# Four edits in one kernel of four mixture-of-experts layers: earlier scans and a TensorE residual in layer 0, layer 2 in plain fp32 with seven weight slots, and expert numbers kept in registers

## The chip, the cores and the metric

One core of a Trainium2 chip runs the whole program. The metric is the device time of one execution in microseconds. TensorE (PE) multiplies matrices, VectorE (DVE), ScalarE (ACT) and GpSimd (POOL) work element by element, and SyncE (SP) only issues DMAs here. Each engine runs its own list of instructions in order, and semaphores join the lists.

## The reference, cut to what matters

`x` is (4, 256, 256): four sequences, 256 tokens, 256 channels, so N = 1024 tokens. `kv` is one more array of that shape, used as key and as value in every layer. Each layer gates `x` with a forward and a backward decayed sum over time and passes the result through a mixture of experts, and adds that to `x`:

```python
def cond(x, kv, w, u, time_emb):                  # per channel, over time t
    tf = sigmoid(sum(time_emb))
    decay = exp(-exp(w)) * (0.5 + 0.5 * tf)
    ek = exp(min(kv, 30)); ekv = ek * kv
    nf, df = forward scan of ekv and of ek: a = a * decay + ekv_t, b = b * decay + ek_t
    nb, db = the same scans backward
    euk = exp(min(u + kv, 30))
    num, den = nf + nb - ekv + euk * kv, df + db - ek + euk
    return sigmoid(x) * num / max(den, 1e-8) * (0.8 + 0.2 * tf)

x = x + top2 of 8 experts: gate * (y @ We + be)                     # layer 0
x = x + top2 of 8 experts with a capacity: silu(y @ Wg) * (y @ Wu) @ Wd     # layer 1
x = x + top2 of 8 experts plus a shared one: gelu(y @ w1 + b1) @ w2 + b2    # layer 2
x = x + top4 of 60 experts plus a shared one                        # layer 3
```

## The kernel before, in words

Channels lie on the partitions. `xT`, `yT` and `mix` are [128, 2, 1024]: two chunks of channels, 1024 tokens. Where tokens are halved, `h` names the half (512 tokens), `c` the chunk, and `quarter(tile, c, h)` one 128x512 block.

**Scans.** There are eight segments (`SEGS`), one for a chunk and a sequence. For each, DVE does `forward` (two scans of 256 columns, line 1146), ACT does `scale` (line 758), DVE does `backward` (two scans, line 1157) and, once the present terms are in, `quotient` (lines 1171, 1175, 1177). In layer 0 PE adds the present terms through an identity (`add_terms`, line 464), from `eukv`, which POOL makes segment by segment (`present`, line 983). In layers 1 to 3 POOL adds them (`sums`, lines 991 to 996). Layer 0's scans run alone at the start; those of layer 1 run beside layer 0's experts, and so on.

**Start.** SP issues `cond`, `wu`, `ident`, both halves of `kv`, `x`, and then the constants. DVE bounds both halves of `kv` (line 1111), makes the decays, `ekv` of chunk 0 (line 1137) and the first exponents (line 1116); POOL makes `ekv` of chunk 1 (line 1025). Only then does `forward(0, 0, 0)` begin.

**Layers 0 to 2** loop over units `q`: one block of 128 hidden rows (or one expert, in layer 0) and one half of the tokens. `spread` (line 453) sends the gate of the unit over the partitions, into `ps_w`. Layer 0's matmuls (line 489) and the second matmuls of layers 1 and 2 (`down1`, line 530; `down2`, line 579) are plain fp32. The first matmuls of layers 1 and 2 (`gate1`, `up1`, `gate2`, line 505) are made of three fp32r products each: weights and input are both split into a high part (ACT: `split_1`, `split_2`, `input_hi`) and a low rest (POOL: `lo_1`, `lo_2`, `input_lo`). Layer 2 has 20 units; the first four (`SHARED2`) are those of the shared expert, which need no gate. Its weights arrive in a ring of three slots. All of a layer's results gather in PSUM in `ps_acc`, and DVE adds them to `xT` (`x_add`, line 1204); then ACT takes the sigmoid and DVE multiplies by `mix` (`y_mult`, line 1212).

**Routing.** PE makes the logits (line 428), DVE picks the top two (`route_top2`, lines 1217 to 1263) and splits the gates in three bf16 parts.

**Layer 3** sorts the tokens by expert into at most 91 tiles of 128 (`MAXTILES`). The number of the expert of each tile goes through DRAM into `te_row`. For each tile SP reads that number into a register (`value_load`, line 394) and issues three loads (lines 397 to 399, together 528 KB) into one of 14 slots (`RING`); from tile 14 on it first waits until the tile 14 places back has been used (`o_ps`, counted up at line 701). ACT and DVE split weights and tokens (lines 924, 926, 1481, 1484), PE multiplies (lines 670, 683, 691, 701), POOL writes the results back by an indirect DMA (line 1076).

Of the kernel before, what the change touches and what calls it, by code (L numbers as in the profile page):

```python
# [7 lines left out]
P = 128  # L8
# [38 lines left out]
AHEAD1 = 4  # L47
DOWNS = 8
SHARED2 = 4
# [13 lines left out]
def build(nc, t):  # L63
    xs = nc.dram_tensor("xs", (XTILES * P, XW), F32, kind="Internal").ap()
    y_out = nc.dram_tensor("y_out", (K3 * N, C), F32, kind="Internal").ap()
    with ExitStack() as ctx:
# [57 lines left out]
        y_hi = sb("y_hi", [P, KC, N], F32R)  # L124
        hid0 = work[:, :, :, :]
# [92 lines left out]
        tf_sum, tf_sig, tf_ready = sem("tf_sum"), sem("tf_sig"), sem("tf_ready")  # L218
        dec_act, dec_ready = sem("dec_act"), sem("dec_ready")
# [10 lines left out]
        bias_in, bias_split = sem("bias_in"), sem("bias_split")  # L230
# [4 lines left out]
        class Ffn:  # L235


            def __init__(self, name, chunks):
# [3 lines left out]
                self.w_in = [sem(f"{name}_w_in{n}") for n in range(3 if name == "f2" else 2)]  # L242
# [92 lines left out]
        def _(sp):  # L335
            sp.dma_start(cond[:, :, :], t["cond"].rearrange("b d -> (b d)").partition_broadcast(P)
                         .rearrange("p (b d) -> p b d", b=B)).then_inc(in_cond, 16)
            sp.dma_start(wu[:, :, :, :], t["wu"]).then_inc(in_w, 16)
            sp.dma_start(ident[:, :], t["ident"]).then_inc(in_ident, 16)
            for c in range(KC):  # L340
                sp.dma_start(kv[:, c, :], t["kvT"][:, c, :]).then_inc(in_kv[c], 16)
# [33 lines left out]
            for j in range(f2.n):  # L375
                if j >= 3:
                    sp.wait_ge(f2.h_used, f2.free(j - 3))
                row = FIRST2[j] * P
                sp.dma_start(wring2[:, j % 3, :], t["w_l2"][row:row + P, :]).then_inc(f2.w_in[j % 3], 16)
# [11 lines left out]
            def load_weights(j):  # L391

                r = j % RING
                e = sp.value_load(te_row[0:1, j:j + 1], min_val=0, max_val=E3 - 1)  # L394
# [24 lines left out]
        def _(pe):  # L419
# [20 lines left out]
            def add_bias(l, b, h, start):  # L440
# [3 lines left out]
                for c in range(KC):  # L444
                    for part in range(3):
                        mm(quarter(ps_acc, c, h), biasp[:, b, part, c * P:(c + 1) * P],
                           gT[:, h * HALF:(h + 1) * HALF], start=start and part == 0, stop=False)
# [19 lines left out]

            over_pairs(pe, SEGS, add_terms, last_peeled=True)
# [8 lines left out]
            add_bias(0, 0, 0, True)  # L477
            for q, (e, h) in enumerate(f0.order):
                if q == 1:
                    turn_gates(0, 1)  # L480
                    add_bias(0, 0, 1, True)
# [41 lines left out]
            def down1(q):  # L523

                j, h = f1.order[q]
                if h == 0:
                    pe.wait_ge(down_in[j % DOWNS], 16 * (j // DOWNS) + 16)
# [1073 lines left out]
```

## Time and profile before

| | us |
|---|---|
| three runs | 665.96, 665.74, 661.04 |
| median | 665.74 |
| the profiled execution: its own time | 662.79 |
| its span from first to last instruction | 661.0 |
| mean granted TensorE clock in the span | 0.942 of full speed |
| busy: PE, DVE, POOL, ACT | 571.9, 497.5, 297.5, 272.1 |
| DMA: moved in the span | 103.84 MB |

The span is the stretch that the profile shows; 1.8 us of the execution lie outside it. The three runs differ by 0.7%. Busy shares are means over stages with different limits, so each stage is read by itself.

### The profile page before, as it was taken

What the parts mean: (1) busy time and instruction counts of PE and PEld (TensorE: products, weight loads), DVE (VectorE), ACT (ScalarE), POOL (GpSimd) and SP (SyncE); (2) the same over time, 40 slices, a digit from 0 to 9 for tenths busy, and PEclk for the clock granted to TensorE, in tenths of its full rate; (3) what the DMA queues carried; (4) which work ended last, traced back from release to release, by engine and by line L of the source; (5) the groups of instructions that cost most, each with busy time, mean ns of one, the idle gap of its engine ahead of it and who ended that gap; (6) DMA issues with size and microseconds to landing.
All of it is one profiled execution on the core that took longest, in us unless ns stands there. A gap on an engine that the chain in (4) does not pass through costs nothing. (4 is left out here: it accounts for less than half of the span.)

```text
span 661.0 us, 9541 instructions
## 1 busy us (share of the span) xinstructions
PE 571.9 (87%) x2484; PEld 408.3 (62%) x2484; DVE 497.5 (75%) x983; ACT 272.1 (41%) x553; POOL 297.5 (45%) x253
## 2 busy tenths in 40 slices
PE   0656699988999999799979996999999999999970
PEld 0435334456566666455564445999999998887860
DVE  5999699977799976489978312788788876776727
ACT  4217100044122216323333121677777776665710
POOL 2990033241334424146410774377777764553520
PEclk9866799989999999899989998799999999999995
DMA  8991011121011010011030698599999999999344
GB/s 283 342 341 58 0 33 32 33 78 43 24 49 48 25 48 1 16 37 45 16 144 1 193 315 267 166 311 293 304 303 287 296 297 298 294 294 264 89 152 167
DMA packets 65084, 103.84 MB, mean 157 GB/s; under 512 B 10485, under 2 KB 37306, under 8 KB 64904
## 3 DMA queue, kind: packets, MB, share of 16 engines
q1 hardware_dynamic: 46616, 82.25, 41.1%
q10 hardware_dynamic: 12512, 12.44, 7.0%
q0 software_dynamic: 5904, 8.56, 4.1%
q8 instruction: 21, 0.34, 0.2%
q14 instruction: 31, 0.25, 0.1%
HBM read 81.18 MB, written 29.74 MB: 168 GB/s over the span
## 5 line engine op out<-in xcount | busy, mean ns | idle before, releaser
L1076 POOL DMA_INDIRECT y_out<-scanbuf,arena x91 | 133.0, 1462 | 96.6 <-ACT scanbuf L953 52.2
L1481 DVE TENSOR_TENSOR w_lo<-arena,w_hi 128x704 fp32r<-128x704 f32 x61 | 54.4, 892 | 34.8 <-ACT w_hi L924 34.8
L683 PE MATMUL ps_acc<-w_hi,xg_hi 128*128 128x352 f32 x182 | 67.6, 371 | 4.9 <-DVE w_lo L1481 3.3
L994 POOL TENSOR_TENSOR scanbuf<-scanbuf,now_n 128x256 f32<-128x256 f32 x24 | 22.6, 941 | 94.7 <-DVE scanbuf L1157 94.7
L683 PE MATMUL ps_acc<-w_hi,xg_lo 128*128 128x352 f32 x182 | 59.6, 328 | 0.0
L683 PE MATMUL ps_acc<-w_lo,xg_hi 128*128 128x352 f32 x182 | 59.4, 327 | 0.0
L489 PE MATMUL ps_acc<-work,wring 128*128 128x512 f32 x128 | 57.4, 592 | 0.0
L1175 DVE RECIPROCAL scanbuf<-scanbuf 128x256 f32<-128x256 f32 x32 | 56.1, 1753 | 1.1
L1146 DVE TENSOR_TENSOR_SCAN scanbuf<-decay,arena 128x256 f32<-128x256 f32 (+1 forms) x64 | 56.0, 916 | 0.3 <-issue 0.2
L924 ACT CAST w_hi<-arena 128x704 fp32r<-128x704 f32 x61 | 47.7, 782 | 14.2 <-DMA arena<-in_w 9.9
L758 ACT ACTIVATE scanbuf<-scanbuf,gain 128x510 f32<-128x510 f32 x32 | 22.7, 717 | 73.7 <-DVE scanbuf L1146 73.7
L1157 DVE TENSOR_TENSOR_SCAN scanbuf<-decay,scanbuf 128x256 f32<-128x256 f32 x64 | 43.2, 716 | 4.5 <-ACT scanbuf L758 4.5
L505 PE MATMUL ps_g<-y_hi,w_hi 128*128 128x512 f32 x84 | 40.6, 564 | 5.4 <-issue 3.2
L1070 POOL DMA_INDIRECT xs<-arena,slot_i x32 | 31.7, 991 | 28.8 <-DVE slot_i L1462 18.0
L804 ACT ACTIVATE work<-ps_g 128x512 f32<-128x512 f32 x22 | 13.2, 598 | 67.1 <-PE ps_g L505 67.0
L683 PEld LDWEIGHTS ps_acc<-w_hi,xg_hi 128*128 128x128 f32 x182 | 35.0, 192 | 9.1 <-DVE w_lo L1481 7.5
L670 PE MATMUL ps_acc<-ident,arena 128*128 128x128 f32 x182 | 35.4, 278 | 5.5 <-DMA arena<-xs 5.5
L489 PEld LDWEIGHTS ps_acc<-work,wring 128*128 128x128 f32 x128 | 24.1, 190 | 24.3 <-issue 23.4
L579 PE MATMUL ps_acc<-work,wring 128*128 128x512 f32 x80 | 38.4, 602 | 0.6 <-DVE work L1397 0.6
L1481 DVE TENSOR_TENSOR w_lo<-late,w_hi 128x704 fp32r<-128x704 f32 x30 | 26.8, 892 | 15.7 <-ACT w_hi L924 15.7
L1484 DVE TENSOR_TENSOR xg_lo<-ps_acc,xg_hi 128x256 fp32r<-128x256 f32 x91 | 37.9, 417 | 0.4 <-ACT xg_hi L926 0.4
L683 PEld LDWEIGHTS ps_acc<-w_lo,xg_hi 128*128 128x128 f32 x182 | 35.4, 195 | 0.0
(222 smaller groups left out, 1343.8 us busy)
## 6 DMA issues: line engine op xcount, KB each, us to landing
arena<-in_w SPq DMA_DIRECT2D x61, 352.0 KB
xs<-zrow SPq DMA_DIRECT2D x4, 3036.0 KB, 23.6
arena<-xs ACTq DMA_DIRECT2D x46, 264.0 KB, 8.4
late<-in_w SPq DMA_DIRECT2D x30, 352.0 KB
arena<-in_w SPq DMA_DIRECT2D x61, 160.0 KB
wring<-in_w_l SPq DMA_DIRECT2D x21, 256.0 KB, 2.7
late<-in_w SPq DMA_DIRECT2D x30, 160.0 KB
arena<-y_out SPq DMA_DIRECT2D x8, 512.0 KB, 6.6
```

Of the source, the lines that this page charges most:

```text
L489: last = mm(quarter(ps_acc, c, h), wring[:, e % 2, k * C + c * P:k * C + (c + 1) * P], hid0[:, q % 2, k, :], start=False, stop=(k == KC - ...
L505: last = mm(ps[:, :], w[:, j % 2, off + k * P:off + (k + 1) * P], quarter(y, k, h), start=(n == 0 and k == 0), stop=(n == 2 and k == KC - 1))
L579: last = mm(quarter(ps_acc, c, h), wring2[:, j % 3, C + c * P:C + (c + 1) * P], prod_h[:, q % 2, :], start=(j == 0), stop=(j == f2.n - 1))
L670: last = nc.tensor.transpose(xt_bank[r % 2][:, c * P:(c + 1) * P], xg[:, j % XRING, c * P:(c + 1) * P], ident[:, :])
L683: last = mm(gu_bank[r % 2], x, w, start=(c == 0 and n == 0), stop=(c == KC - 1 and n == 2))
L924: nc.scalar.copy(w13_hi[:, r % 2, :], w13[r]).then_inc(wt_hi, 1)
L1076: nc.gpsimd.indirect_dma_start(y_out, bass.IndirectOffsetOnAxis(ap=xg[:, j % XRING, C:C + 1].bitcast(I32), axis=0), o3[:, j % ORING, :], N ...
L1146: v.tensor_tensor_scan(fwd[:, par, side, :], dec, seg(src, s), 0.0, ALU.mult, ALU.add).then_inc(fwd_step, 1)
L1157: v.tensor_tensor_scan(both[:, par, side, ::-1], dec, fwd[:, par, side, ::-1], 0.0, ALU.mult, ALU.add).then_inc(back_step, 1)
L1175: v.reciprocal(rden[:, par, :], rden[:, par, :]).then_inc(m_step, 1)
L1481: v.tensor_tensor(w13_lo[:, r % 2, :], w13[r], w13_hi[:, r % 2, :].bitcast(F32), ALU.subtract).then_inc(wt_lo, 1)
L1484: v.tensor_tensor(xg_lo[:, r % 2, :], xt_bank[r % 2], xg_hi[:, r % 2, :].bitcast(F32), ALU.subtract).then_inc(xt_lo, 1)
```

## The change

It has four parts, in the order of the program.

1. Layer 0's start. The first half of `kv` is issued second instead of fourth. DVE bounds only that half before the first scan; the other half is bounded after it. The first exponents and `ekv` of chunk 1 are POOL's, in the order exponents, two present terms, `ekv`, the other present terms. ACT's exponentials are split by chunk and put between its first `scale`s. The splitting of layer 0's bias moves from DVE to POOL, and the decays of layers 2 and 3 and the token numbers move behind layer 1's first four units.
2. Layer 0's residual. PE writes `x` into `ps_acc` through the identity before anything else, so that `ps_acc` ends up holding the new `x`. ACT takes the sigmoid from PSUM, and copies `ps_acc` to `xT` between its first two `silu1`. Both `x_add(f0, ...)` of DVE go.
3. Layer 2 in plain fp32: `gate2` multiplies unsplit weights and unsplit `yT`; `split_2`, `lo_2` and layer 2's `input_hi` and `input_lo` go. The ring has seven slots, four of them in the space of layer 1's `wdown`. ACT makes gate sigmoids after `gelu2(0)` and after `gelu2(1)` instead of both after the second, and PE turns the gates before the third `down2` instead of after it.
4. Experts: after the loads of tiles 0 to 13 SP reads the numbers of tiles 14 to 37 (`KNOWN` = 24) into registers, and issues their loads from there.

```diff
+            sp.dma_start(kv[:, 0, :], t["kvT"][:, 0, :]).then_inc(in_kv[0], 16)
             sp.dma_start(wu[:, :, :, :], t["wu"]).then_inc(in_w, 16)
+            sp.dma_start(kv[:, 1, :], t["kvT"][:, 1, :]).then_inc(in_kv[1], 16)
             sp.dma_start(ident[:, :], t["ident"]).then_inc(in_ident, 16)
...
-                if j >= 3:
-                    sp.wait_ge(f2.h_used, f2.free(j - 3))
+                if j == 3:
+                    sp.wait_ge(f1.h_used, f1.free(DOWNS - 1))
+                elif j == 5:
+                    sp.wait_ge(f1.h_used, 2 * f1.n)
+                elif j >= RING2:
+                    sp.wait_ge(f2.h_used, f2.free(j - RING2))
...
             for j in range(RING):
-                load_weights(j)
+                load_weights(j, expert_of(j))
+            early_experts = [expert_of(j) for j in range(RING, RING + KNOWN)]
             for j in range(RING, MAXTILES):
-                load_weights(j)
+                load_weights(j, early_experts[j - RING] if j < RING + KNOWN else expert_of(j))
...
+            pe.wait_ge(in_x, 16)
+            for c in range(KC):
+                for h in range(2):
+                    mm(quarter(ps_acc, c, h), ident[:, :], quarter(xT, c, h), start=True, stop=False)
             over_pairs(pe, SEGS, add_terms, last_peeled=True)
...
-                project(f2, 2, ps_g, 0, q).then_inc(f2.g_done, 1)
+                j, h = f2.order[q]
+                if h == 0:
+                    pe.wait_ge(f2.w_in[j % RING2], 16 * (j // RING2) + 16)
+                if j == 0:
+                    pe.wait_ge(y_ready, 4 * 2 + 2 * h + 2)
+                for k in range(KC):
+                    last = mm(ps_g[:, :], ring2[j % RING2][:, k * P:(k + 1) * P], quarter(yT, k, h),
+                              start=(k == 0), stop=(k == KC - 1))
+                last.then_inc(f2.g_done, 1)
...
+            exp_ek(0)
+            exp_euk0(0)
...
             scale(0, 0, 0)
+            exp_ek(1)
             scale(0, 1, 1)
+            exp_euk0(1)
...
+            for h in range(2):
+                for c in range(KC):
+                    nc.scalar.copy(quarter(xT, c, h), quarter(ps_acc, c, h)).then_inc(x_upd, 1)
             silu1(1)
...
-            input_hi(2, 0)
-            split_2(0)
-            split_2(1)
             input_sigmoid(2, 1)
-            input_hi(2, 1)
             gelu2(0)
+            gate_sigmoid(4, 0)
             gelu2(1)
-            gate_sigmoid(4, 0)
             gate_sigmoid(5, 1)
...
+            exponent(0)
+            pool.wait_ge(euk_ready, 1)
+            for s in range(2):
+                present(s)
             pool.wait_ge(ek_ready, KC)
-            tt(ekv[:, last, :], ek[:, last, :], kv[:, last, :], ALU.mult).then_inc(ekv_ready, 1)
-            pool.wait_ge(euk_ready, 1)
-            for s in range(SEGS):
+            tt(ekv[:, 1, :], ek[:, 1, :], kv[:, 1, :], ALU.mult).then_inc(ekv_ready, 1)
+            for s in range(2, SEGS):
+                if s == B:
+                    pool.wait_ge(euk_ready, KC)
                 present(s)
             for l in range(1, LAYERS):
                 exponent(l)
+            split_bias()
...
-            for l in range(1, LAYERS):
-                decays(l)
+            decays(1)
             route_top2(0, 0, 2)
...
-                if q == 2 * f0.n - 1:
-                    x_add(f0, 0)
...
             for q in range(3, AHEAD1):
                 mult1(q)
+            for l in range(2, LAYERS):
+                decays(l)
+            link(v.tensor_scalar(token[:, :], tbl8[:, :], pcol[:, 0:1], None, ALU.add))
```

## Rows read from the trace of the kernel before

**Rows 1.** Stretches: us, busy (x instructions) of each engine, granted clock, DMA share, GB/s.

```profile
0.00:62.00 62.00, 25.79 (x70) 17.93 (x70) 52.91 (x76) 24.30 (x26) 36.38 (x26) 0.80 0.86 273
284.00:332.00 48.00, 47.47 (x157) 26.81 (x156) 46.74 (x61) 16.30 (x28) 23.74 (x25) 1.00 0.10 28
547.00:620.00 73.00, 68.64 (x400) 60.17 (x399) 51.48 (x114) 47.20 (x115) 33.45 (x29) 1.00 0.98 273
```

**Rows 2.** Timeline of the start: start us, us, engine, line, output<-input, [idle before].

```profile
6.59 0.69 DVE L1111 TENSOR_SCALAR arena<-arena 128x1024 f32<-128x1024 f32 x1 [2.39 <-DMA arena<-in_kvT]
...
10.14 2.33 POOL L1025 TENSOR_TENSOR arena<-arena 128x1024 f32<-128x1024 f32 x1 [7.52 <-ACT arena L740]
10.18 3.38 DVE L1137 TENSOR_TENSOR arena<-arena 128x1024 f32<-128x1024 f32 x1
...
14.92 2.43 DVE L1146 TENSOR_TENSOR_SCAN scanbuf<-decay,arena 128x256 f32<-128x256 f32 x4
19.58 2.03 DVE L1146 TENSOR_TENSOR_SCAN scanbuf<-decay,arena 128x256 f32<-128x256 f32 x2
23.66 0.39 DVE L1171 TENSOR_SCALAR scanbuf<-ps_g 128x256 f32<-128x256 f32 x1
```

**Rows 3.** Line 1001, POOL's exponents: ns min/median/max, first and last start us.

```profile
L1001 POOL TENSOR_SCALAR arena<-arena,wu x6: 3702/3704/4642, 25.0 to 44.9; 128x1024 f32<-128x1024 f32 x6
```

**Rows 4.** Timeline, end of layer 0's scans and its routing.

```profile
44.01 1.25 DVE L1157 TENSOR_TENSOR_SCAN scanbuf<-decay,scanbuf 128x256 f32<-128x256 f32 x2
60.90 3.55 PE L428 MATMUL ps_w<-routers,yT 128*128 128x8 f32 x16 [4.32 <-DVE yT L1212]
67.79 0.38 DVE L1217 MAX8 mx<-ps_w 128x8 f32<-128x8 f32 x4
71.07 0.39 DVE L1217 MAX8 mx<-ps_m 128x8 f32<-128x8 f32 x4
```

**Rows 5.** Timeline where layer 0 goes over to layer 1.

```profile
132.63 7.03 PE L489 MATMUL ps_acc<-work,wring 128*128 128x512 f32 x16
134.56 1.28 DVE L1204 TENSOR_TENSOR xT<-xT,ps_acc 128x512 f32<-128x512 f32 x2
143.57 1.19 PE L505 MATMUL ps_g<-y_hi,w_hi 128*128 128x512 f32 x2 [2.01 <-issue]
```

**Rows 6.** Timeline of PE at layer 2's start.

```profile
257.70 0.70 PE L505 MATMUL ps_g<-y_hi,w_hi 128*128 128x512 f32 x2 [1.23 <-issue]
269.47 0.93 PE L505 MATMUL ps_g<-y_hi,w_hi 128*128 128x512 f32 x2 [2.14 <-ACT work L814]
283.85 0.39 PE L453 MATMUL ps_w<-late 128*128 128x512 bf16 x1
```

**Rows 7.** Timeline of one unit of layer 2 on PE, and the last `spread`.

```profile
284.08 1.88 PE L579 MATMUL ps_acc<-work,wring 128*128 128x512 f32 x4
...
286.26 0.62 PE L505 MATMUL ps_g<-y_hi,w_lo 128*128 128x512 f32 x2
...
331.70 0.39 PE L453 MATMUL ps_w<-late 128*128 128x512 bf16 x1
```

**Rows 8.** Line 394 on SP, the reading of an expert number: ns min/median/max.

```profile
L394 SPq TENSOR_LOAD <-te_row x91: 427/515/982, 368.9 to 608.5; - x91
L394 SPq FUSED_REGOPS  x91: 152/152/181, 369.5 to 609.1; - x91
```

**Rows 9.** Timeline of SP: the last issue of tile 13 and the first of tile 14.

```profile
404.94 0.33 SPq L399 DMA_DIRECT2D arena<-in_w  x1
421.55 0.36 SPq L397 DMA_DIRECT2D arena<-in_w  x1
```

**Rows 10.** Two stretches of the expert stage, columns as in rows 1.

```profile
415.00:420.00 5.00, 5.00 (x21) 4.81 (x20) 3.23 (x7) 3.05 (x7) 0.00 (x0) 0.50 0.11 38
420.00:425.00 5.00, 5.00 (x32) 4.65 (x32) 3.27 (x9) 3.29 (x8) 1.75 (x2) 1.00 0.58 164
```

**Rows 11.** The chain that ended last: start us, us, what.

```profile
535.38 14.90 DMA arena<-in_w
```

More of the change, by code:

```diff
@@ L124, in build @@
         y_hi = sb("y_hi", [P, KC, N], F32R)
+        wpair = wdown[:, :, :].rearrange("p (s a) n -> p s (a n)", a=2)
+        ring2 = [wring2[:, n, :] for n in range(3)] + [wpair[:, n, :] for n in (2, 3, 0, 1)]
         hid0 = work[:, :, :, :]
@@ L446, in add_bias @@
                         mm(quarter(ps_acc, c, h), biasp[:, b, part, c * P:(c + 1) * P],
-                           gT[:, h * HALF:(h + 1) * HALF], start=start and part == 0, stop=False)
+                           gT[:, h * HALF:(h + 1) * HALF], start=False, stop=False)
             def spread(f, q, row, h, lead=0):
@@ L737, in _, with exp_ek, exp_euk0 @@
             fn(base_decay[:, :, :], ew[:, :, :], ACT.Exp, scale=-1.0).then_inc(dec_act, 1)
[L738 removed]
+            def exp_ek(c):
                 act.wait_ge(kmin, c + 1)
                 fn(ek[:, c, :], ek[:, c, :], ACT.Exp).then_inc(ek_ready, 1)
+            def exp_euk0(c):
+                act.wait_ge(ukmin, c + 1)
+                fn(euk[:, 0, c], euk[:, 0, c], ACT.Exp).then_inc(euk_ready, 1)
             def exp_euk(l):
[L743 removed]
+                act.wait_ge(ukmin, l + KC)
                 fn(euk[:, l], euk[:, l], ACT.Exp).then_inc(euk_ready, 1)
[L746 removed]
+            exp_ek(0)
+            exp_euk0(0)
             def input_sigmoid(l, h):
@@ L882, in _ @@
                 gelu2(q)
-                for j in range(4, f2.n):
-                    if q == f2.free(j - 2) - 1:
-                        split_2(j)
                 if q % 2 == 0 and q // 2 - 2 < SEGS:
@@ L1107, in _, with bounded @@
             v.tensor_reduce(tf[:, :], cond[:, :, :], AX.X, ALU.add).then_inc(tf_sum, 1)
-            for c in range(KC):
+            def bounded(c):
                 dve.wait_ge(in_kv[c], 16)
                 v.tensor_scalar(ek[:, c, :], kv[:, c, :], 30.0, None, ALU.min).then_inc(kmin, 1)
-            dve.wait_ge(in_w, 16)
-            def exponent(l):
-                for c in range(KC):
-                    ins = v.tensor_scalar(euk[:, l, c], kv[:, c], wu[:, 1, l, c:c + 1], 30.0, ALU.add, ALU.min)
-                ins.then_inc(ukmin, 1)
             def decays(l):
@@ L1129, in _ @@
             link(v.tensor_scalar(tfout[:, :], tf[:, :], 0.2, 0.8, ALU.mult, ALU.add))
+            for c in range(KC):
+                go(v.tensor_copy(tfout8[:, c * B:(c + 1) * B], tfout[:, :]))
+            bounded(0)
             dve.wait_ge(dec_act, 2)
             decays(0)
-            for c in range(KC):
-                go(v.tensor_copy(tfout8[:, c * B:(c + 1) * B], tfout[:, :]))
-            for c in range(KC - 1):
-                dve.wait_ge(ek_ready, c + 1)
-                link(v.tensor_tensor(ekv[:, c, :], ek[:, c, :], kv[:, c, :], ALU.mult))
-            exponent(0)
+            dve.wait_ge(ek_ready, 1)
+            link(v.tensor_tensor(ekv[:, 0, :], ek[:, 0, :], kv[:, 0, :], ALU.mult))
             def forward(l, s, par):
@@ L1288, in _ @@
             dve.wait_ge(in_const, 16 * 11)
-            link(v.tensor_scalar(token[:, :], tbl8[:, :], pcol[:, 0:1], None, ALU.add))
-            for k in range(K3):
-                v.tensor_scalar(tokidx[:, k, :], token[:, :], float(K3), float(k), ALU.mult, ALU.add).then_inc(tokidx_ready, 1)
-            dve.wait_ge(bias_in, 16 * 6)
-            split(biasp[:, :, 0], biasp[:, :, 1], biasp[:, :, 2], bias[:, :, :], biasr[:, :, :], bias_split)
-            for l in range(1, LAYERS):
-                decays(l)
+            decays(1)
             route_top2(0, 0, 2)
@@ L1367, in _ @@
                 mult1(q)
+            for l in range(2, LAYERS):
+                decays(l)
+            link(v.tensor_scalar(token[:, :], tbl8[:, :], pcol[:, 0:1], None, ALU.add))
+            for k in range(K3):
+                v.tensor_scalar(tokidx[:, k, :], token[:, :], float(K3), float(k), ALU.mult, ALU.add).then_inc(tokidx_ready, 1)
             forward(2, 0, 0)
```

95 lines of the change are left out of this document (47 added, 48 removed).

## The prediction

> **What bounds the kernel now.** I read the stretches first [rows 1]. Each says which engine has no idle time in it. In the first 62 us DVE is busy 52.9 and PE 25.8: the scans of layer 0 run alone, so whatever lets DVE begin them sooner counts in full. In layer 2 (284 to 332) PE is busy 47.5 of 48 and DVE 46.7, so both are full, and work added to PE there must show. In the expert stage (547 to 620) the DMA share is 0.98 and PE has idle time again: the weights come too late. The timelines then give the order of events around each edit, and the chain that ended last shows what the late tiles waited for: 14.90 us from SP's issue of a load to its landing [rows 11]. I take so long a landing, with the DMA engines full, as a backlog in the DMA engines and not as slow issuing.
>
> **Part 1, start of layer 0.** Before, the first half of `kv` is bounded at 6.59, `ekv` of chunk 0 takes DVE 3.38 us because POOL's `ekv` of chunk 1 (2.33 us) holds it back, DVE's exponents follow, and the first scan starts at 14.92 [rows 2]. After, `kv` goes out two issues sooner, each some 0.45 on SP, so the bound starts at about 5.65 and ends at 6.35. The exponential on ACT takes about 1.1 (from the first bound's end at 7.28 to POOL's start at 10.14 two of them and the second bound's 0.69 fit in), `ekv` about 1.05 (3.38 less 2.33), so the first scan starts near 8.7, with the small decays in between. That is 6.2 us sooner. Not all of it arrives. The exponents are POOL's now and cost 3.70 each [rows 3], against 0.7 each on DVE (two between 13.56 and 14.92). They start when both halves of `kv` are in, near 7.8, and end near 15.3. `scale(0, 0, 0)` is queued on ACT behind `exp_euk0(0)`, which waits for the first of them: 11.5, plus 1.1, plus 0.7, so DVE's first `backward` starts at 13.3 and has idled 1.4. The first present term comes at 16.3, and PE's sum follows, so the first `quotient` starts near 19 or 20, where it started at 23.66 [rows 2]. The eight scans after that are as long as before. What POOL's eight `present` and its `ekv` take from DVE now falls inside the busy stretch: a pair of scans beside `present` takes 2.03 [rows 2], one beside nothing 1.25 [rows 4]. I count 3.4 us won at the second `quotient`. The bias is split on POOL near 50 to 56, beside DVE's last scans; its two subtractions may lengthen two pairs by 0.6 each, so 1.2 is given back. Term: -2.2, from -4.5 to +2.5. The upper end is the case in which POOL's exponents hold `ekv` of chunk 0 back, below. The identity matmuls of `x` are eight PE instructions of 0.43 at full clock or 0.86 at half, some 5 us from 11 on, and PE was idle until 18.5: they are covered by the wait for the present term. Uncovered, they would cost up to 2 us at the first `quotient`; I count nothing.
>
> A rule speaks against this part. The only rows where DVE and POOL both multiply two SBUF inputs show DVE waiting for POOL to end (3.38 against 2.33); scans beside POOL's exponents, at 44.01 for one, are not lengthened [rows 2 to 4]. The Trainium skill, SBUF — State Buffer, section "SBUF: two separate sides", says that the port pair shared by both is an exclusive lock held for a whole instruction. By that, DVE's `ekv` and second bound would wait up to 3.7 us each for POOL's exponents. The scan at 44.01 disagrees with it, the multiplication at 10.18 agrees.
>
> **Routing of layer 0.** DVE finds the first maximum at 67.79, although PE began the logits at 60.90 and needed 3.55 for them, thus had them at 64.5. Between lie the token numbers, the bias split and three sets of decays [rows 4]. Only one set stays, and the maximum now waits for PE: 67.79 less 64.5 is 3.3. The second half starts at 71.07 and needs its own logits, which follow the first by 3.4; it moves by 3.2. Term: -3.2, from -3.5 to -2.5.
>
> **Part 2, layer 0 to layer 1.** `x_add` is 1.28 on DVE, ahead of the last `quotient` [rows 5]. It goes, so `y_mult(1, 0)` and the splitting of the input come 1.28 sooner; the router matmuls wait for PE itself, which is in its last 16 matmuls until 139.6 [rows 5]. `gate1(0)` at 143.57 waited for POOL's rest of the weights, which is queued behind `input_lo`. It gains what the input gains, about 1.0. ACT's four copies to `xT`, some 2.4 us, stand before `silu1(1)`, at a time when ACT waits for PE; covered. If not, they would delay the second unit by up to 1. Term: -1.0, from -1.3 to 0. The two sets of decays and the token numbers, 2.4 us on DVE, land before `forward(2, 0, 0)` and `weigh1(0)`, while PE has `gate1(4)` and `up1(4)` to do, 2.9 us. What sticks out is about +0.4, from 0 to +2.4.
>
> **Part 3, layer 2.** First the steady units. One call in plain fp32 is two PE instructions: `down2` makes two calls and shows four, in 1.88 with the last alone 0.59, so 0.43 each. An fp32r product takes 0.62 for two with the last alone 0.39, so 0.23 [rows 7]; sixteen in 7.03 give 0.43 too [rows 5]. Six products were 1.38; two calls are four instructions, 1.72. So PE's unit becomes 0.23 for `spread` and 8 x 0.43, together 3.67. Before, 14 units went from 283.85 to 331.70, 3.42 each [rows 6, 7], which is more than PE's own 3.34 since DVE was just as full. POOL's `lo_2` is gone, so DVE becomes the lighter of the two. Term: 14 x 0.25 = +3.5, from +2.5 to +5.
>
> Then the beginning. `gate2(0)` ran at 257.70, after the splitting; at 269.47 PE waited for ACT's switch between gelu and sigmoid; up to the sixth unit, at 283.85, it waited once more for weights of the ring of three [rows 6]. I lay the new order out: logits end at 256.3, `gate2(0)` to 258.0, gelu to 258.8, gate sigmoids to 260.5, gelu to 262.5, sigmoids to 264.2, gelu to 266.2; each change of table costs ACT 1.28, and there are two more of them. PE meanwhile does `gate2(1)` to 261.4, `down2(0)` to 263.1, `gate2(2)`, `down2(1)` to 266.5, `gate2(3)`, the turning of the gates, `down2(2)` to 270.3, `gate2(4)`, `spread`, `down2(3)` to 273.9, twelve bias matmuls to 276.5 and `gate2(5)` to 278.2. There the `spread` of 283.85 stands. Term: -5.6, from -7 to -3. The end of the layer is DVE's chain from the last products, as before. Layer 2 in all: -2.1.
>
> **Part 4, the experts.** Before, SP is done with tile 13 at 404.94 plus 0.33 and waits until 421.55 for a slot, its reading for tile 14 done [rows 9]. Now it reads 24 numbers there. One is 0.515 plus 0.152 and small gaps, about 0.80 [rows 8]; 24 are 19.2, so the load of tile 14 is issued near 424.6, 3 us late. SP then needs 1.6 a tile instead of 2.4 and has caught up after four tiles. But from 425 on the DMA engines are full, so only what they do before that counts: in 420 to 425 they had a share of 0.58 [rows 10], about 2.9 us of work, of which the new order leaves some 0.5. About 0.4 comes back by the denser loading up to 435. Since the late tiles wait for the DMA engines, the end moves by that: +2.0. Bounds: with the shortest gaps (0.72) tile 14 comes at 422.6, and it costs nothing; with 1.03 a number, the whole gap between two tiles' loads, it comes at 430, +6.5. If issuing were the limit after all, 24 tiles spare 0.11 each against PE's 2.26 a tile, -2.6.
>
> **Sum.** -2.2 - 3.2 - 1.0 + 0.4 - 2.1 + 2.0 = -6.1, against the profiled execution's own 662.79: 656.7. The profiled execution lies 2.95 under the median of the three runs and 1.5 under their mean; for the time that a set of runs gives I add 1.0: 657.7.
>
> **Rivals.** (a) POOL's exponents block DVE at the start, as POOL's `ekv` did before: `ekv` of chunk 0 meets the first exponent, both near 7.5. If POOL is first, the first scan starts at 12.3, or at 16 if the second exponent goes ahead too, and part 1 is worth +0 to +2.5 instead of -2.2: 660 to 662.5. For it speaks the 3.38; against it the unhindered scans. Chance 0.15. (It is what the rule of SBUF — State Buffer, of the Trainium skill, would do here.) (b) Issuing is the bound of the expert stage: SP's 2.4 a tile is longer than PE's 2.26, and the readings were the difference. Then part 4 is -2.6 instead of +2: 653. For it speaks that the chain is full of SP's issues; against it the 14.90 and the full DMA engines. Chance 0.2. (c) The one on the slower side: the readings are slower in a row than in the loop. Each 1 us by which tile 14 comes later is lost by engines that are full until the end. With the slowest load seen, 0.982 [rows 8], one number is 1.3, tile 14 comes at 436.5, and the term is +13: 669. It decides from 1.15 a number on, where the term is +8 and the whole change nil. Chance 0.05 for slower than before, 0.1 more for its milder form near 1.03, 661 to 664. (d) Layer 2's start does not shrink as laid out, since two more table switches and the routing chain on DVE hold it: -2.5 instead of -5.6, 660.8. Chance 0.1. The forecast itself, 655.5 to 660, has 0.4.
>
> **Chances.** A change of less than 1% (6.7 us) can hardly be told from none here, as the three runs spread by 0.7%. Faster by over 1% means under 659.1: the forecast for about three quarters of its 0.4, (b) for all, and some of the combinations: 0.53. Slower by over 1%: 0.06. The rest, 0.41. The range leaves out the worst of (c) and the happiest sum: 649 to 665.
>
> **What would show it.** The first scan near 8.7 and the first `quotient` near 20; POOL's exponents at 3.7 each and DVE's `ekv` at 1.1, not longer; the first maximum right behind the first logits; in layer 2 no `w_hi`, four instructions for a `gate2`, 3.67 a unit, and 20 to 21 us from the first `gate2` to the sixth `spread`, against 26; the first load of tile 14 more than 19 us behind the last of tile 13; landings of late loads as long as now. If those landings were short, or the DMA share in the late stage fell under 0.9, my reading of the expert stage would be wrong, and that is the term with the widest ends.

## The result and the profile after

| | before | after |
|---|---|---|
| median | 665.85 us, 661.04 to 667.86 | 655.11 us, 651.73 to 658.26 (4 runs) |
| ratio | | 0.985, 95% interval 0.9805 to 0.9895 |
| profiled execution, its span | 662.79, 661.0 us | 654.62, 652.8 us |

The change makes the kernel 1.5% faster. The forecast was 657.7 for the median and 656.7 for the profiled execution. One table sets every term of the forecast beside the same stretch in the two profiled executions. A stretch runs from one event to the next; its change is the difference of its two lengths.

| stretch | before | after | change | forecast |
|---|---|---|---|---|
| start to the last `y_mult` of layer 0 | 59.47 | 56.82 | -2.65 | -2.2 |
| to the first unit of layer 0's experts | 17.55 | 14.56 | -2.99 | -3.2 |
| to the second router's logits | 62.58 | 64.18 | +1.60 | 0 |
| to `gate1(0)` | 3.97 | 3.09 | -0.88 | -1.0 |
| to the turning of layer 1's gates | 16.50 | 19.36 | +2.86 | +0.4 |
| to the third router's logits | 94.56 | 94.67 | +0.11 | 0 |
| to the sixth unit's `spread` in layer 2 | 29.22 | 24.05 | -5.17 | -5.6 |
| to layer 3's logits | 52.40 | 55.36 | +2.96 | +3.5 |
| to the first expert product | 77.63 | 76.45 | -1.18 | 0 |
| to the last expert product | 219.51 | 216.66 | -2.85 | +2.0 |
| sum | | | -8.19 | -6.1 |

The parts of the table that the edits to layers 0, 1 and 2 touch directly came out near their terms. Three lines did not: two stretches got longer by 4.5 us together, and the expert stage got shorter, not longer.

**Start.** Timeline of the kernel after, columns as in rows 2, then POOL's exponents of layer 0 and DVE's first scan alone (ns min/median/max, start).

```profile
5.47 0.69 DVE L1144 TENSOR_SCALAR arena<-arena 128x1024 f32<-128x1024 f32 x1 [0.28 <-DMA arena<-in_kvT]
7.38 1.23 DVE L1163 TENSOR_TENSOR arena<-arena 128x1024 f32<-128x1024 f32 x1
7.75 8.23 POOL L1026 TENSOR_SCALAR arena<-arena,wu 128x1024 f32<-128x1024 f32 x2 [5.14 <-DMA arena<-in_kvT]
8.64 2.07 DVE L1171 TENSOR_TENSOR_SCAN scanbuf<-decay,arena 128x256 f32<-128x256 f32 x2
10.63 0.66 DVE L1144 TENSOR_SCALAR arena<-arena 128x1024 f32<-128x1024 f32 x1
11.21 1.26 DVE L1171 TENSOR_TENSOR_SCAN scanbuf<-decay,arena 128x256 f32<-128x256 f32 x2
...
19.16 0.42 DVE L1196 TENSOR_SCALAR scanbuf<-ps_g 128x256 f32<-128x256 f32 x1 [0.53 <-PE ps_g L475]
...
25.80 0.39 DVE L1196 TENSOR_SCALAR scanbuf<-ps_u 128x256 f32<-128x256 f32 x1
```

```profile
L1026 POOL TENSOR_SCALAR arena<-arena,wu x2: 3704/4070/4436, 7.7 to 12.3; 128x1024 f32<-128x1024 f32 x2
...
L1171 DVE TENSOR_TENSOR_SCAN scanbuf<-decay,arena x1: 1487/1487/1487, 8.6 to 8.6; 128x256 f32<-128x256 f32 x1
```

The first scan starts at 8.64 where 14.92 stood [rows 2], 6.3 sooner; the forecast had 8.7. DVE's `ekv` takes 1.23 instead of 3.38, and POOL's first exponent, started beside it, 4.44 instead of 3.70. The first scan takes 1.49, the later ones 0.66. The first `quotient` is at 19.16, 4.5 sooner. The second is at 25.80; before, it stood here:

```profile
28.62 0.40 DVE L1171 TENSOR_SCALAR scanbuf<-ps_u 128x256 f32<-128x256 f32 x1
```

So 2.8 us are won there, and 2.65 of them are left at the end of the scans.

**Routing of layer 0 and the two longer stretches.** Timeline of PE and DVE, and five stretches of the kernel after, columns as in rows 1.

```profile
58.25 3.55 PE L439 MATMUL ps_w<-routers,yT 128*128 128x8 f32 x16 [5.14 <-DVE yT L1240]
...
61.84 0.39 DVE L1245 MAX8 mx<-ps_w 128x8 f32<-128x8 f32 x4 [1.65 <-PE ps_w L439]
...
71.38 5.31 PE L504 MATMUL ps_acc<-work,wring 128*128 128x512 f32 x8
...
80.93 3.60 PE L504 MATMUL ps_acc<-work,wring 128*128 128x512 f32 x8
...
138.65 0.70 PE L520 MATMUL ps_g<-y_hi,w_hi 128*128 128x512 f32 x2 [1.25 <-issue]
```

```profile
60.00:64.00 4.00, 4.00 (x20) 4.00 (x21) 2.15 (x20) 0.30 (x2) 0.00 (x0) 0.50 0.02 4
64.00:76.00 12.00, 9.61 (x24) 4.70 (x26) 7.57 (x35) 0.77 (x3) 0.00 (x0) 0.55 0.00 0
76.00:140.00 64.00, 60.25 (x165) 27.62 (x166) 57.28 (x85) 10.69 (x18) 21.43 (x26) 1.00 0.13 39
140.00:148.00 8.00, 8.00 (x28) 6.97 (x27) 3.05 (x22) 4.86 (x8) 3.73 (x3) 0.50 0.29 89
148.00:160.00 12.00, 9.96 (x46) 7.32 (x47) 8.17 (x29) 6.21 (x9) 1.32 (x1) 0.92 0.09 24
```

DVE's first maximum, which came 3.3 us behind its logits before [rows 4], now waits for PE, as forecast. But the same eight matmuls that take 3.60 at 80.93 take 5.31 at 71.38: the granted clock is 0.50 there, the lower of the two levels (1.2 GHz). The same again from 140 to 148, where layer 1's first products lie. These are the +1.60 and most of the +2.86.

**Layer 2.** Timeline of PE: its start, one unit, the last `spread`.

```profile
254.38 1.96 PE L592 MATMUL ps_g<-yT,wring 128*128 128x512 f32 x4
...
266.55 0.39 PE L447 MATMUL ps_w<-identb,late 128*128 128x128 bf16 x4
...
276.73 0.38 PE L464 MATMUL ps_w<-late 128*128 128x512 bf16 x1
...
302.27 0.38 PE L464 MATMUL ps_w<-late 128*128 128x512 bf16 x1
302.49 1.88 PE L604 MATMUL ps_acc<-work,wdown 128*128 128x512 f32 x4
304.20 1.88 PE L592 MATMUL ps_g<-yT,wdown 128*128 128x512 f32 x4
305.92 0.38 PE L464 MATMUL ps_w<-late 128*128 128x512 bf16 x1
...
327.82 0.38 PE L464 MATMUL ps_w<-late 128*128 128x512 bf16 x1
```

A unit is 3.65, from one `spread` to the next, and so is the mean of the 14 units (327.82 less 276.73); the forecast was 3.67. From the first `gate2` to the sixth `spread` it is 22.35 where 26.15 stood [rows 6]. The forecast's list of signs says 20 to 21, but the order that it lays out, with `gate2(0)` from 256.3 and the `spread` at 278.2, gives 21.9.

**Experts.** SP's reading for tiles 14 to 37 (ns min/median/max, first and last start), the last issue of tile 13 and the first of tile 14, the stretches that answer to rows 10, and the late landing in the chain.

```profile
L400 SPq TENSOR_LOAD <-te_row x24: 265/267/618, 398.3 to 411.8; - x24
L400 SPq FUSED_REGOPS  x24: 147/147/152, 398.9 to 412.1; - x24
```

```profile
397.97 0.33 SPq L409 DMA_DIRECT2D arena<-in_w  x1
415.32 0.36 SPq L407 DMA_DIRECT2D arena<-in_w  x1
```

```profile
415.00:420.00 5.00, 5.00 (x34) 4.65 (x33) 4.08 (x11) 3.57 (x10) 3.00 (x2) 1.00 0.76 215
420.00:425.00 5.00, 5.00 (x34) 4.65 (x33) 4.01 (x9) 3.74 (x10) 3.57 (x3) 1.00 0.95 302
```

```profile
580.76 15.40 DMA late<-in_w
```

The 24 readings start 0.587 us apart (13.5 over 23 steps), not 0.80, because a load in a row takes 0.267 where the one in the loop took 0.515 [rows 8]. They are done at 412.3, and the slot for tile 14 comes free 3 us after that. So the first late load isn't late at all. It comes 17.35 us behind the last issue of tile 13, where the forecast wanted more than 19.

### The profile page after: what moved, and what is told of

The parts are those of the page before. It is cut to its first block and busy times, and to the rows that moved or that the text cites. A ratio compares the mean times of both kernels' runs of the same rounds, so it can differ in the third digit from the quotient of the medians.

```text
span 652.8 us, 9434 instructions
## 1 busy us (share of the span) xinstructions
PE 581.3 (89%) x2439; PEld 405.6 (62%) x2452; DVE 487.8 (75%) x972; ACT 270.8 (41%) x546; POOL 295.8 (45%) x246
## 5 line engine op out<-in xcount | busy, mean ns | idle before, releaser
L504 PE MATMUL ps_acc<-work,wring 128*128 128x512 f32 x128 | 59.1, 607 | 0.1
L1503 DVE TENSOR_TENSOR w_lo<-late,w_hi 128x704 fp32r<-128x704 f32 x30 | 26.8, 895 | 16.5 <-ACT w_hi L949 16.5
L1045 POOL TENSOR_TENSOR w_lo<-wring,w_hi 128x512 fp32r<-128x512 f32 x11 | 14.0, 1274 | 49.3 <-ACT w_hi L818 49.3
L1026 POOL TENSOR_SCALAR arena<-arena,wu 128x1024 f32<-128x1024 f32 x8 | 32.4, 4048 | 5.7 <-DMA arena<-in_kvT 5.1
```

The costliest lines, as they stand in the source:

```text
L504: last = mm(quarter(ps_acc, c, h), wring[:, e % 2, k * C + c * P:k * C + (c + 1) * P], hid0[:, q % 2, k, :], start=False, stop=(k == KC - ...
L1503: v.tensor_tensor(w13_lo[:, r % 2, :], w13[r], w13_hi[:, r % 2, :].bitcast(F32), ALU.subtract).then_inc(wt_lo, 1)
```

## Experiments

Each experiment was timed beside the kernel before, and its ratio is to the runs of the kernel before that were timed with it (medians 666.24, 667.84 and 666.08). So kernels are compared by their ratios first. The table has the results, and from the profiled executions the stretches that the experiments are about: A from the first unit of layer 0 to the second router, B from `gate1(0)` to the turning of layer 1's gates, C from the first `gate2` to the sixth `spread`, D from there to layer 3's logits, E from the first to the last expert product.

| kernel | median us | ratio to before (95%) | A | B | C | D | E |
|---|---|---|---|---|---|---|---|
| before | | | 62.6 | 16.5 | 26.2 | 52.4 | 219.5 |
| after | 655.11 | 0.985 (0.9805 to 0.9895) | 64.2 | 19.4 | 22.4 | 55.4 | 216.7 |
| e1_no_early | 655.76 | 0.9845 (0.9796 to 0.9894) | 64.0 | 19.4 | 22.4 | 55.4 | 217.8 |
| e2_only_early | 662.98 | 0.9964 (0.9931 to 0.9997) | 62.6 | 19.4 | 27.7 | 52.2 | 219.8 |
| e3_no_reading | 651.24 | 0.9794 (0.9747 to 0.9842) | 62.5 | 16.0 | 22.4 | 55.4 | 213.9 |
| e4_fewer_bytes | 649.47 | 0.974 (0.9688 to 0.9791) | 63.9 | 19.4 | 22.4 | 55.4 | 210.9 |
| e5_warm | 653.34 | 0.9807 (0.9766 to 0.9848) | 62.5 | 16.0 | 22.4 | 55.4 | 218.4 |
| e6_ring_only | 663.14 | 0.995 (0.9916 to 0.9984) | 64.3 | 16.5 | 24.4 | 52.5 | 216.2 |
| e7_fp32_ring3 | 654.98 | 0.9842 (0.9788 to 0.9896) | 62.5 | 15.9 | 22.4 | 55.4 | 217.9 |
| e8_warm_less | 655.21 | 0.9836 (0.9787 to 0.9886) | 64.2 | 15.9 | 22.3 | 55.4 | 219.0 |
| e9_mixed | 651.60 | 0.9791 (0.974 to 0.9842) | 63.9 | 19.4 | 21.7 | 52.5 | 217.2 |
| e10_mixed_warm | 650.80 | 0.9776 (0.9727 to 0.9826) | 62.6 | 16.0 | 21.7 | 52.5 | 219.9 |

**The experts: is the early reading worth anything?** Part 4 taken out of the kernel after:

```diff
-KNOWN = 24
+KNOWN = 0
```

> The changed kernel without its fourth part: no number is read ahead, each is read before its tile's loads as in the kernel before. The expert stage, from the first expert product to the last, was 3 us shorter in the changed kernel's trace. Theory A (reading cost issue time in front of tile 14 to 37, and denser issues fill the DMA engines earlier): 2 to 3 us slower than the changed kernel, ratio to before 0.989 to 0.990 against 0.985, and the DMA share between tile 14's first issue and 5 us later back from 0.95 to below 0.9. Theory B (the 3 us were luck of the DMA landings, the part is worth nothing): equal to the changed kernel within 0.2%.

The ratio is that of the kernel after, 0.9845 against 0.985. Its tile 14 is issued 6.7 us after the first expert product, as in the kernel after (415.32 less 408.54 is 6.8): in both SP waits for the slot. The loads behind it do come closer together with part 4: in the 5 us from the first issue of tile 14 the DMA share is 0.76 in the kernel after and 0.66 in this one. No gain in the whole time follows that these intervals could show. Part 4 alone on the kernel before:

```diff
+            early_experts = [expert_of(j) for j in range(RING, RING + KNOWN)]
             for j in range(RING, MAXTILES):
-                load_weights(j)
+                load_weights(j, early_experts[j - RING] if j < RING + KNOWN else expert_of(j))
```

> The kernel before with the fourth part alone. My forecast for it was +2 us (readings in a row at 0.80 us, tile 14 late). Theory A: the readings end before the slot is free, tile 14 is issued as soon as before, and the end comes 2 to 3 us sooner (ratio 0.996). Theory B: ratio 1.000. The forecast's own theory: 1.003.

0.9964, so between 0.2 and 4.6 us are gained. My term, +2.0, is ruled out for this kernel. Rival (b)'s -2.6 is not: it lies inside. In the kernel after, the intervals of the two ratios leave part 4 anything from a loss to a gain of some 4 us, so what it is worth there stays open. In this run B is 19.4 although nothing of the edit runs at that time; this stretch has two lengths whatever the kernel.

Then the reading was left out altogether. Tile j takes the weights of expert j modulo 60, so the output uses other experts' weights, of the same size:

```diff
             def expert_of(j):
-                return sp.value_load(te_row[0:1, j:j + 1], min_val=0, max_val=E3 - 1)
+                return j % E3
```

> The changed kernel with no expert number read at all: tile j takes the weights of expert j mod 60, so this leaves out the choice of the expert. All 91 tiles are then issued as fast as slots come free. Issue-bound theory: the waits of ACT for weights go, some 8 us of PE's idle time with them, 6 to 8 us faster than the changed kernel. DMA-bound theory: at most 1 to 2 us faster, landings stay near 15 us in the late stage and PE still waits there.

The median is 651.24, the ratio 0.9794; the intervals of this kernel and the kernel after overlap (0.9842 above 0.9805), so 3 to 4 us are likely but not shown. That lies between the two theories, which wanted 6 to 8 and at most 1 to 2. E is 213.9, less than in any of the ten kernels that load all weights and read all numbers. The late landing in the chain still takes 15.65 us. And without the readings the issues themselves get longer. The second load of a tile, from 472 us on, here and in the kernel after (ns min/median/max, first and last start):

```profile
L408 SPq DMA_DIRECT2D arena<-in_w x35: 427/739/1858, 472.4 to 593.9; - x35
```

```profile
L408 SPq DMA_DIRECT2D arena<-in_w x35: 317/318/1328, 477.6 to 603.1; - x35
```

The least of them is longer by 0.11, the median by 0.42. So SP is now held up at its issues, at a DMA share of 1.01 to 1.06, and the landings are as long as before: most of what the late tiles wait for is in the DMA engines. The order of the addresses changes with this edit too, since neighbouring tiles no longer read the same expert; the gain can't be put down to SP alone.

Last, fewer bytes. From tile 14 on, 8 of 80 rows of the first piece of `w2` are loaded (144 of 528 KB less); the rest of that piece stays what an older tile left in the slot, so the output is not the reference's:

```diff
-                sp.dma_start(w2[r][0:EVEN], t["w2"][bass.ds(e * IH, EVEN), :]).then_inc(w_tile[r], 16)
+                even = EVEN if j < RING else 8
+                sp.dma_start(w2[r][0:even], t["w2"][bass.ds(e * IH, even), :]).then_inc(w_tile[r], 16)
```

> The changed kernel in which tiles from 14 on load 8 instead of 80 rows of the second weight's first piece (144 KB of 528 less; the rest of the slot keeps an older tile's weights, which leaves part of the weights out). Same issues, same readings. DMA-bound theory: the late tiles are no longer late, PE runs at 2.27 us a tile to the end, 6 to 8 us faster than the changed kernel, landings of a few us. Issue-bound theory: SP still needs 2.4 a tile after tile 37, so at most 2 us faster.

One late stretch of the kernel after, and then of this kernel, columns as in rows 1:

```profile
540.00:600.00 60.00, 56.82 (x335) 50.35 (x334) 42.77 (x96) 39.77 (x96) 27.49 (x25) 1.00 1.03 285
```

```profile
540.00:600.00 60.00, 60.00 (x373) 55.34 (x372) 48.43 (x108) 43.40 (x106) 43.63 (x27) 1.00 0.78 242
```

The number of issues and readings is the same, only the bytes are fewer. PE is busy 60.0 of 60 instead of 56.8, the DMA share falls from 1.03 to 0.78, and E from 216.7 to 210.9. The interval of the ratio, up to 0.9791, lies under that of the kernel after. And SP is no faster here:

```profile
548.33 0.36 SPq L407 DMA_DIRECT2D arena<-in_w  x1
...
550.69 0.36 SPq L407 DMA_DIRECT2D arena<-in_w  x1
```

One tile takes SP 2.36, more than PE's 2.26, in this kernel as in the kernel before (median 2.39 behind tile 38). With short landings that costs PE nothing, since the loads run up to 14 tiles ahead of it. So issuing alone is not the bound: the bytes are, with PE close behind. Where the landings take 15 us, a later issue does mean a later tile, and e3 leaves room for a share of the issuing of up to 3 us in E.

**Layer 2: the ring or the plain fp32?** The ring of seven alone on the kernel before, its split products kept:

```diff
-                if j >= 3:
-                    sp.wait_ge(f2.h_used, f2.free(j - 3))
+                if j == 3:
+                    sp.wait_ge(f1.h_used, f1.free(DOWNS - 1))
+                elif j == 5:
+                    sp.wait_ge(f1.h_used, 2 * f1.n)
+                elif j >= RING2:
+                    sp.wait_ge(f2.h_used, f2.free(j - RING2))
```

> The kernel before with seven weight slots in layer 2 and its split fp32r products kept. If the ring alone made the start of layer 2 shorter, the stretch from the first gate product to the sixth unit's spread falls from 26.2 by more than 2 us. If ACT's switches and the splitting made it long, it falls by less than 1 us and the total is equal to before within 0.2%.

And the kernel after with a ring of three:

```diff
-RING2 = 7
+RING2 = 3
...
-                if j == 3:
-                    sp.wait_ge(f1.h_used, f1.free(DOWNS - 1))
-                elif j == 5:
-                    sp.wait_ge(f1.h_used, 2 * f1.n)
-                elif j >= RING2:
+                if j >= RING2:
```

> The changed kernel with three weight slots in layer 2 instead of seven. Slots come free two units later than weights are wanted: the fifth unit waits some 2 to 3 us for its weights, and the total is 2 to 3 us slower than the changed kernel. If the ring is worth nothing without the splitting, equal within 0.2%.

The ring alone makes C 24.4, against 26.2 in the kernel before and 27.7 in the second experiment: 1.7 to 3.3 less, which is not clearly more than the 2 that were to speak for the ring. With plain fp32 it makes nothing, 22.4 with seven slots and with three. The seven slots help only the kernel whose weights are also split. The moved gate sigmoids of ACT and the earlier turning of the gates are in every kernel with plain fp32 units and in none without them, so what they give of the shorter C no run here separates.

**The clock.** Idle products (128x512, through the identity, into a bank that the next real product starts anew) hold PE busy before it has work. First ten of them: five before layer 0's logits, two behind, two after the first bias, one before `gate1(0)`:

```diff
+            warm(ps_g, 5)
...
+                warm(ps_g, 2)
...
+                warm(ps_g, 2)
...
+            warm(ps_u, 1)
```

> The changed kernel with ten more products of the identity and x into a PSUM bank that nobody reads, put where PE waits: five before layer 0's logits, two behind them, two behind the first bias, one before layer 1's first gate product. In the changed kernel's trace the granted clock is 0.50 to 0.65 from 64 to 76 us and 0.50 from 140 to 148, and 3.9 us of what layer 0's start and routing had won were gone by the end of layer 1. Theory A (that loss is PE's clock, half as fast after a pause or a run of small products): logits in 1.9 instead of 3.6 us each, the first unit of layer 0 in 3.6 instead of 5.3, together 3 to 6 us faster than the changed kernel. Theory B (the loss is in waits between engines and the clock hides behind them): no gain, or 1 to 3 us slower by the added products.

The logits took 1.95 and 2.37 instead of 3.55 each, the first unit 3.60, and B is 16.0. But idle products behind the logits themselves fell on a half clock, and the first unit starts at 73.37 instead of 71.38. The ratio, 0.9807, isn't told apart from 0.985. With fewer of them (five, one behind each half, one before `gate1(0)`, none behind the bias):

```diff
+            warm(ps_g, 5)
...
+                warm(ps_g, 1)
...
+            warm(ps_u, 1)
```

> The kernel after with five idle products (128x512, into a bank that the next real product starts anew) before layer 0's logits, one behind each half of them, and one before layer 1's first gate product; none behind the biases. Theory A, the first units of layer 1 and the stretch up to the turn of layer 1's gates are longer in some executions only because the granted clock is half there: the five early products raise the clock while TensorE still waits for the exponents, so that the logits take about 2 us instead of 3.6 and the first unit of layer 1 starts at 71.0 to 71.4 us and its eight products take 3.6 us instead of 5.3; from the first unit to the second router 62.5 us instead of 64.1. Together 2 to 3.5 us less than the kernel after, ratio to the kernel before 0.980. Theory B, the clock falls for a reason that a few products do not touch: the first unit takes 5.3 us again and the time is that of the kernel after, ratio 0.985.

PE in this kernel, and its stretch that answers to the one with the clock at 0.50 in the kernel after:

```profile
58.95 1.94 PE L439 MATMUL ps_w<-routers,yT 128*128 128x8 f32 x16
...
70.16 5.29 PE L509 MATMUL ps_acc<-work,wring 128*128 128x512 f32 x8
...
79.69 3.60 PE L509 MATMUL ps_acc<-work,wring 128*128 128x512 f32 x8
```

```profile
140.00:148.00 8.00, 6.97 (x36) 5.35 (x36) 5.17 (x23) 7.10 (x10) 3.69 (x3) 1.00 0.17 51
```

Half of theory A came true. The logits ran at the full clock, and the first unit started at 70.16. But then the clock fell just there, and its eight products took 5.29 again. In layer 1 the clock stayed at 1.00. At the third router this kernel was 4.6 us ahead of the kernel after (248.07 against 252.68), but its expert stage ended at 625.65, against 625.20. The medians are the same, 655.21 and 655.11. So the products change where the clock falls, and no gain in the whole time is shown.

**Both forms in one layer.** If the start of layer 2 gains from plain fp32 and its steady part loses, each can have its own form. Chunks 0 and 1 (four units) stay plain, and from chunk 2 on `gate2` is split again:

```diff
+                if j >= 2:
+                    project2(q).then_inc(f2.g_done, 1)
+                    return
...
-            for q in range(2, SHARED2):
-                gelu2(q)
+            gelu2(2)
+            input_hi(2, 0)
+            split_2(2)
+            gelu2(3)
...
+            input_hi(2, 1)
+            split_2(3)
...
+            input_lo(2, 0)
+            lo_2(2)
+            input_lo(2, 1)
+            lo_2(3)
```

> The kernel after, with layer 2's first two chunks (four units) in plain fp32 as there, and its other chunks in the split form of before (three fp32r products instead of one fp32 product, their two splits on ScalarE and GpSimd). Theory A, the gain of layer 2's start comes only from the first units' not waiting for splits of input and weights, and the loss later only from 3.65 us for a steady unit against 3.42: gate product 1 of layer 2 to the fifth unit's spread stays at 22.4 to 23.2 us (before 26.15), from there to the third router 52.6 to 53.3 us instead of 55.36, in all 2 to 3 us less than the kernel after, ratio to before 0.981. Theory B, the splits for the third chunk still hold up ScalarE and GpSimd beside the turn of the gates, and the start loses what the later units win: start 24 to 26 us, the sum within 1 us of the kernel after.

PE in this kernel: the first split product, the sixth unit's `spread` and the last one.

```profile
268.84 0.94 PE L595 MATMUL ps_g<-y_hi,w_hi 128*128 128x512 f32 x2
...
276.48 0.39 PE L464 MATMUL ps_w<-late 128*128 128x512 bf16 x1
...
324.48 0.39 PE L464 MATMUL ps_w<-late 128*128 128x512 bf16 x1
```

Theory A: C is 21.7, shorter still than in the kernel after, and the 14 units take 3.43 each (48.0 over 14) instead of 3.65; D is 52.5 instead of 55.4. Layer 3's logits start at 329.02 instead of 332.09. The median is 651.6. With the idle products of the eighth kernel added (both diffs together):

> Both edits together: the idle products ahead of and behind layer 0's logits and before layer 1's first gate product, and layer 2 with two chunks in plain fp32 and the rest in the split form. If both gains hold and touch different stages they add up: 4 to 6 us less than the kernel after, 649 to 651 us, ratio to the kernel before 0.976. If the expert stage is bound by the arrival of its weights from the start of their loading, whose start is set by free buffers and not by the end of layer 2, the earlier end of layer 2 only makes a longer wait for the first tiles, and less than half of the gain reaches the end.

650.80 us, ratio 0.9776, the lowest of the kernels that load all their weights and read all their numbers, and 4.3 us under the median of the kernel after. Its interval, 0.9727 to 0.9826, overlaps that of the kernel after, 0.9805 to 0.9895, so the order of those two is likely and not proved. Layer 3's logits start 8.4 us sooner than in the kernel after (323.71), the last expert product 4.2 (620.96). Over the ten profiled executions that load all weights and read all numbers, the last expert product moves by 0.90 us for each us by which layer 3's logits move (a line fitted through the ten points), and single ones lie up to 3 us off the line. Gains of earlier stages arrive, but a single execution can hide them.

## Why the prediction was right, and where its steps missed

- **The time.** 657.7 was forecast and 655.11 came. The gain was put at 6.1 us in the profiled execution and was 8.2. This closeness owes something to luck: misses of opposite sign, below, nearly cancel. The slow clock cost 4.5 in the profiled execution, and the expert stage came out 4.9 under its term.
- **Start, -2.2.** Measured -2.65. The order of events came as laid out: first scan at 8.64 (8.7), first `quotient` at 19.16 (19 or 20). The term's two parts missed in opposite directions: 2.8 instead of 3.4 were won at the second `quotient`, and 0.2 instead of 1.2 given back behind it, since POOL's two subtractions for the bias began at 52.20, when DVE's scans were over (51.6). The identity products of `x` ended at 15.6, before PE's first sum at 17.16: covered, as counted. Rival (a), POOL's exponents holding `ekv`, did not happen. But its case, POOL first, never came: `ekv` began 0.3 us or more ahead of the first exponent in all nine profiled executions with the new start, here 7.38 against 7.75. What that order would cost is not shown. Inside an exponent DVE ran mostly unhindered. Something of the rival is there on a small scale: the exponent that started while `ekv` had 0.86 us left is 0.73 longer than the next, and the first scan 0.83 longer than the later ones. The Trainium skill, SBUF — State Buffer, section "SBUF: two separate sides", says that whichever of the two engines starts first holds the shared port pair for its whole instruction, where DVE's is in a 2-port mode or has two SBUF inputs. The exponent that came second agrees with it, with its 0.73. DVE's second bound (0.66 at 10.63) and its scans at 11.21 (1.26), both inside the exponent that ran until 12.19, do not: waits for its end would have been 1.6 and 1.0 us.
- **Routing, -3.2.** -2.99. The maximum follows the logits.
- **Layer 0 to layer 1, -1.0 and +0.4.** `gate1(0)` came 0.88 closer to the router. The moved decays can't be read off in the kernel after itself, where the clock adds to the same stretch; in the five profiled executions in which the clock stays up (e3, e5, e7, e8, e10) that stretch is 15.9 to 16.0, against 16.5 before, where the granted clock was 0.81 from 139 to 148. So some of these 0.5 us are the clock's, and a small cost of the decays could hide there; none is to be seen.
- **The clock was missing from the sum.** Stretches A and B have two lengths each, about 62.5 and 64.2, and 16.0 to 16.5 and 19.4, and take them in both kinds of kernels. B is 19.4 in e2, which is the kernel before up to the experts, and 15.9 in e7, which is the kernel after with fewer slots. A is 64.3 in e6, which is the kernel before up to layer 2, and 62.5 in e7. So the 4.5 us between the two profiled executions can't be put down to the change. Whether it makes the long form more frequent is not shown: each stretch is long in four of the six executions with layers 0 and 1 as in the kernel after, and in one of the three as in the kernel before. Without those 4.5 us the stretches up to the sixth `spread` give -11.6, and the forecast's terms up to there -11.6 as well.
- **Layer 2's start, -5.6.** -5.17. Rival (d), -2.5, is refuted. The ring, which I had counted among the reasons, gives none of it (e7). What is left is that nothing waits for a split, together with the moved gate sigmoids, which no run tells apart.
- **Layer 2's steady units, +3.5.** +2.96, at 3.65 a unit. The mixed kernel shows that this loss isn't needed for the gain at the start.
- **Experts, +2.0: the step that failed.** I took 0.80 us for a reading, from the readings in the loop [rows 8], where each stands behind a wait and between DMA issues. In a row it is 0.587. With 24 x 0.587 = 14.1 after the last issue of tile 13, in place of 19.2, the readings end 3 us before the slot is free, and the term is 0: my lower bound, which I called the case of the shortest gaps. Rival (c), the slower reading, is refuted by the same number. Rival (b), issuing as the bound, is not settled by its number, -2.6: e2 allows it, and e1 can't tell. As the only bound it is refuted by e4, where bytes alone bring 5.8 us in E at SP's same 2.36 a tile. As a part it stands (E is 213.9 in e3). My reading of the 14.90 us landing as a backlog held, and with it the sign that the DMA share stays over 0.9.
- **The rest, -2.85 and -1.18 in the last two stretches**, comes from no edit that I can name. E lies between 216.2 and 219.9 in the ten kernels that read and load all their weights, in no order by what was edited (219.5 in the kernel before, 219.8 in e2 and 219.9 in e10; 216.2 in e6). The clock at its start does not order them: in the first 5 us it is 0.50 in the kernel before and in e10, but 0.69 in e2, and E is among the longest in all three. The stretch ahead of it lies between 76.5 and 79.4 in the ten. What sets the two in one execution stays open. The two gave the profiled execution after 4.0 us that nothing had forecast, and the clock took 4.5.

## What to carry to other kernels

Cost an instruction in the surroundings in which it will run: a register load that took 0.515 us between waits and issues takes 0.267 in a row, and the loss of 2 us forecast from the first was ruled out where part 4 was tried alone. Before you put a stretch's change down to an edit, look whether the same stretch has two lengths among kernels that don't differ there; here stretches came out 1.6 and 3.4 us longer, at a granted clock of 0.50 in part of them, in executions of either kind. And when an edit wins at the start of a layer and loses in its steady part, ask whether each part can have its own form: four plain fp32 units followed by split ones kept the gain and gave back the loss.

## What the runs showed of the hardware

- A `gate2` of 128x512 takes 6 x 0.23 = 1.38 us split and 4 x 0.43 = 1.72 in plain fp32, yet a whole unit of layer 2 differs by less, 3.43 against 3.65, as PE then has idle moments in the split form (42.72 busy of 44 in e9).
- The sixteen router matmuls of 8 columns took 3.55 at 0.50 and 1.94 at 1.00; in the kernel after the clock was 0.50 from 60 to 64 though PE was busy 4.00 of 4 us there. Idle products ahead of them raised it for them and did not keep it up for the unit that came after a pause of 2.6 us.
- An exponent of POOL that began 0.86 us before DVE's `ekv` ended took 0.73 longer, and DVE's first scan behind it 0.83 longer. DVE's second bound and later scans, inside the same exponent, took 0.66 each, no longer than elsewhere.
- With the DMA engines full (share 1.01 or more), the late loads in the chains took 12 to 17 us from issue to landing, whether SP read numbers or not (12.00 and 14.07 in e1, 15.40 in the kernel after, 15.65 in e3, 17.02 in e9). Without the readings SP's issue of a tile's second load took 0.43 us at least and 0.74 in the median of one group; with them 0.32 at least and in the median.
